# Early score groups for the maxima, and an expert stage that writes the output itself

## The chip, the cores and the metric

The kernel runs on 1 core of one Trainium2 chip. The time is the device time of one execution in microseconds; three runs of the kernel before gave 1327.92, 1330.22 and 1331.62, median 1330.22. Engines: PE is TensorE, PEld its weight loads, DVE is VectorE, ACT is ScalarE, POOL is GpSimd, SP is SyncE, which issues DMAs here. A "q" behind a name means the engine's sequencer.

## The reference

32 batches of 256 tokens with 128 features pass two blocks, each gated by a modulation `mod` per batch:

```python
ga, gb = ...            # gates, from silu(c) @ wmod, kept at least 0.25 in size
h = layernorm(x) * (1 + ca) + sa
x = x + ga * gated_linear_attention(h)
h = layernorm(x) * (1 + cb) + sb
x = x + gb * ffn(h)

def ffn(x):
    x = x + mla_attention(rmsnorm(x))        # 16 heads of 8, causal softmax
    return x + moe(rmsnorm(x))               # 4 experts, the largest logit takes the token
def moe(x):                                  # per token, its expert e
    return relu(x @ W1[e].T + b1[e]) @ W2[e].T + b2[e]     # hidden size 512
```

So the output of a token is `x + gb * (r + y)`: x after the first block, r the residual after the second attention, y its expert's output.

## The kernel before, in words

The first block (to about 405 us) isn't touched; it leaves x in SBUF (`x_res`) and the modulation in DRAM (`rowmod_dram`). Then `feed_forward` has three stages, each a loop over `turns` (L640): a few turns written out, a hardware loop of several turns a pass, a few written out. Every engine has its own program and its own queue of instructions in program order; semaphores join them.

**Batch stage** (turns -4 to 34, three a loop pass). In turn i each engine works on eight batches at different depths: NORM is batch i+4, PROJ i+3 (projections), STACK i+2 (q and k parts to DRAM and back, stacked), MAXI i+1 (row maxima of the scores), PROB i and LATE i-1 (exponentials and values), TAIL i-2 (output projection, second norm, gate logits), ROUTE i-3 (where each token's row goes). A turn has eight slots j; the order within a slot is written out by hand in each engine's `body`. In slot 0 TensorE does two groups of scores for exponentials (L1542), then `chains` (L1609): the placing matmuls of ROUTE (L1618 to L1621, which wait by `reader_before` for `on_ready`, VectorE's normalised output L1297 at the end of the turn before), the transposes of `on` and of `a1` (L1529), and then maxima group 0 and group 1 (L1578 to L1582). VectorE takes the maxima from PSUM (L1286), group 0 and 1 at the start of its slot 0 and 1, then `rest_of` (L1310), which waits for ScalarE's copy of the rotated keys (L1158), which waits for GpSimd's addition `rotated` (L1066). GpSimd's order around it: a causal mask (L1044) in every slot, in slot 6 the two indirect DMAs that scatter a batch's rows of 129 floats (normalised h and the token's number, tile `a2`) to `rows_dram` sorted by expert (L1113), in slot 7 the splitting of the maxima in three (L1053 to L1059), in slot 0 of the next turn `rotated`. The residual r is written over h in `r_res` (L1421). SP sends the parts (L944), the split maxima (L959, L967) and the stack loads (L977 to L980). Ahead of the first turn SP fills spare rows of `rows_dram` from `filler` (L928) and then loads the first modulation rows (L951).

**Plan** (L1454 to L1475): VectorE works out the table of tiles, 64 full ones plus up to 4: for each its first row and its expert. GpSimd scatters filler rows behind each region (L1120). SP waits for all scatters.

**Expert stage** (68 tiles of 128 sorted rows, four a loop pass). At turn i: SP reads tile i+3's row from the table and loads it (L996). TensorE transposes tile i+1 (L1730), does the second layer of tile i-2 (L1738, L1740) and the first layer of tile i (L1750, L1753). VectorE copies the weights of the tile's expert to fixed places: for tile i+1 the first layer's (L1483) and its bias (L1484), for tile i-1 the second layer's (L1495, L1496), each pair behind a read of the expert's number from the table (L921), and the token numbers of tile i (L1490), which wait for the scatter of tile i-4. ScalarE copies the transposed rows (L1239), applies ReLU (L1250) and copies the result (L1245); GpSimd scatters it to `y_dram` by token number (L1129).

**Output stage** (16 turns of two batches): SP loads y and the gate (L1007, L1011), VectorE does three operations of 128x512 (L1508, L1511, L1516), SP stores (L1015).

Of the kernel before, what the change touches and what calls it, by code (L numbers as in the profile page):

```python
# [7 lines left out]
F32 = mybir.dt.float32  # L8
# [643 lines left out]
BATCH_TURNS = (-4, 6, 27, B + 2, B, 3, 3)  # L652
TILE_TURNS = (-3, 4, SORTED_TILES - 4, SORTED_TILES + 1, SORTED_TILES, 4, 2)
OUT_TURNS = (-2, 2, B // 2 - 2, B // 2, B // 2, 2, 2)


def feed_forward_constants(nc, ctx, a):
# [31 lines left out]
    filler = sb("filler", [P, D + 2 * NE])  # L689
# [36 lines left out]
def feed_forward(nc, out, x_res, ident, mhalf, rowmod_dram, constants):  # L726
# [21 lines left out]
    with ExitStack() as ctx:  # L748
# [5 lines left out]
        def sem(name):  # L754
# [19 lines left out]
        xc = sb("xc2", [P, TB, D])  # L774
        mod_bc = sb("mod_bc", [P, 2, D])
        sqj = sb("sqj", [P, TB, D])
# [26 lines left out]
        sqk = sb("sqk", [P, TB, D])  # L803
# [3 lines left out]
        a2 = [sb(f"a2_{n}", [P, TB, D + 1]) for n in range(3)]  # L807
# [13 lines left out]
        past = sb("past", [P, NE, B * TB])  # L821
        tiles_of = sb("tiles_of", [P, NE])
        tile0 = sb("tile0", [P, NE])
        region_of = sb("region_of", [P, SORTED_TILES, NE])
        tiles_before = sb("tiles_before", [P, SORTED_TILES, NE])
        tile_f = sb("tile_f", [P, 5, SORTED_TILES])
        table = sb("table", [P, 2, SORTED_TILES], I32)

        w1_now = [pexp[:, 0, n * HID:(n + 1) * HID] for n in range(2)]
        w2_now = [o_sb[:, 2 * n:2 * n + 2, :].rearrange("p a (b d) -> p (a b) d", d=D) for n in range(2)]  # L830
        b1_now = [parts[0:96, n, :, :].rearrange("p x t -> p (x t)") for n in range(2)]
        b2_now = [parts[0:96, 2, n, 0:D] for n in range(2)]
# [3 lines left out]
        ys = [rt2[:, n // 2, n % 2 * D:(n % 2 + 1) * D] for n in range(4)]  # L836
        gat = [o_sb[:, 2 * n:2 * n + 2, :].rearrange("p b (t d) -> p b t d", t=TB) for n in range(2)]
        gate = [rt1[:, n, :].rearrange("p (b d) -> p b d", b=2) for n in range(2)]
        fin1, fin2, res = ([pexp[:, n, x * 2 * T:(x + 1) * 2 * T].rearrange("p (b t d) -> p b t d", b=2, t=TB)
                            for n in range(2)] for x in range(3))  # L840
        to = [sb(f"to{n}", [P, 1], U32) for n in range(4)]
# [12 lines left out]
        rows_dram = nc.dram_tensor("rows_dram", (NE * REGION + NE * P, D + 1), F32, kind="Internal").ap()  # L854
        y_dram = nc.dram_tensor("y_dram", (B * T + 2 * NE * P, D), F32, kind="Internal").ap()
# [4 lines left out]
        gb_in = [sem("gb_in0"), sem("gb_in1")]  # L860
# [9 lines left out]
        gat_in = [sem("gat_in0"), sem("gat_in1")]  # L870
# [4 lines left out]
        res_out = [sem("res_out0"), sem("res_out1")]  # L875
# [6 lines left out]
               "hidden_set": 2, "output_set": 2}  # L882
# [6 lines left out]
                 "xsTp xsT_ready hidden_set output_set hidT_mm hidT_ready y_mm ys_ready to_ready fin1_ready fin2_ready res_ready").split()  # L889
# [26 lines left out]
        LOAD, ROWS, HIDDEN, SECOND, OUTPUT, BACK = 3, 1, 0, -1, -2, -2  # L916
        GATHER = 2

        def row(cell, engine, most):

            return nc.values_load(cell, engines=(engine,), min_val=0, max_val=most)  # L921

        @block.sync
        def _(sp):
            sp.wait_ge(pool_set, FILLS)
            sp.wait_ge(w_set, 6)
            for x in range(NE):
                sp.dma_start(rows_dram[NE * REGION + x * P:NE * REGION + (x + 1) * P, :],  # L928
                             filler[:, NE + x:NE + x + D + 1]).then_inc(spare_out, 16)
# [17 lines left out]
            def body(i, on_):  # L947
# [21 lines left out]
                if on_(STACK):  # L969
# [20 lines left out]
            def tile_body(i, on_):  # L990
                if on_(LOAD):
# [4 lines left out]
                    sp.dma_start(xs[n.c % 4][:, :], rows_dram[bass.ds(at_row, P), :]).then_inc(tile_in[n.c % 4], 16)  # L996
# [6 lines left out]
            def out_body(i, on_):  # L1003
                if on_(GATHER):
                    s = i + GATHER
                    wait(sp, "fin1_ready", s + -2)
                    sp.dma_start(gat[s.par].rearrange("p b t d -> p (b t) d"),  # L1007
                                 y_dram[bass.ds(s.n * 2 * T, 2 * T), :].rearrange("(t p) d -> p t d", p=P))\
                      .then_inc(gat_in[s.par], 16)
                    wait(sp, "fin2_ready", s + -2)  # L1010
                    sp.dma_start(gate[s.par], rowmod_dram[bass.ds(s.n * 2, 2), 3, :].unsqueeze(0).broadcast_to([P, 2, D]))\  # L1011
                      .then_inc(gb_in[s.par], 16)
                if on_(0):
                    wait(sp, "res_ready", i)
                    sp.dma_start(out[bass.ds(i.n * 2, 2)].rearrange("b (t p) d -> p (b t) d", p=P),  # L1015
                                 res[i.par].rearrange("p b t d -> p (b t) d")).then_inc(res_out[i.par], 16)
            for n in range(4):
                sp.wait_ge(y_out[n], 16 * (SORTED_TILES // 4))
            turns(sp, out_body, *OUT_TURNS)
            for n in range(2):  # L1020
                sp.wait_ge(res_out[n], 16 * (B // 4))
# [112 lines left out]
        def _(act):  # L1134
# [38 lines left out]
            def body(i, on_):  # L1173
                for j in range(SLOTS):
# [4 lines left out]
                    if j == 0 and on_(PROJ):  # L1179
                        s = i + PROJ  # L1180
                        copied(s, "a1Tp", ("q_mm", s + -1), a1T[:, :], PS[:, MB, 0:T], "a1T_ready")
# [625 lines left out]
```

## Time and profile before

| | us |
|---|---|
| median of 3 runs | 1330.22 |
| the profiled execution | 1331.87 |
| its span, first to last instruction | 1330.1 |

| engine | busy us | share |
|---|---|---|
| TensorE | 1071.1 | 81% |
| VectorE | 969.3 | 73% |
| ScalarE | 643.7 | 48% |
| GpSimd | 656.1 | 49% |

The shares are means over stages with different limits. Forty slices of the span, tenths busy, show the stages: the batch stage runs from about slice 13 to 33, the expert stage from 34 to 38, the output stage is the last one and a half.

```profile
PE   3869999999952788888888888888888864999940
...
DVE  2759999999844777877877878878788623555547
ACT  2334645546411366656556566566566541444420
POOL 0542322322225476777677677777776553444420
PEclk9879999999985799999999999999999986999985
DMA  7100000000002643433434434434344201121138
```

### The profile page before, as it was taken

To read this page: it belongs to the slowest core of one execution; us is meant where nothing else is said; L and a number is where in the kernel's file an instruction comes from. 1 tells how busy PE (TensorE), PEld (TensorE's weight loads), DVE (VectorE), ACT (ScalarE), POOL (GpSimd) and SP (SyncE) were. 2 spreads that over 40 slices of the span, in tenths; PEclk is the share of its full clock that TensorE was granted. 3 is DMA by queue.
4 is the path that set the end of the run, shared out by engine and by line. 5 is a ranking of instruction groups with operands and counts; after the bars stand their busy time and mean duration, and the time that the engine had idled before them with its cause. 6 is when DMAs were issued, how large, how long until landed. Compare 5 with 4: busy or idle time off the path is not lost.

```text
span 1330.1 us, 33978 instructions
## 1 busy us (share of the span) xinstructions
PE 1071.1 (81%) x9664; PEld 765.5 (58%) x9664; DVE 969.3 (73%) x2464; ACT 643.7 (48%) x1553; POOL 656.1 (49%) x1056
## 2 busy tenths in 40 slices
PE   3869999999952788888888888888888864999940
PEld 1446566565641465656565565656566544999940
DVE  2759999999844777877877878878788623555547
ACT  2334645546411366656556566566566541444420
POOL 0542322322225476777677677777776553444420
PEclk9879999999985799999999999999999986999985
DMA  7100000000002643433434434434344201121138
GB/s 218 42 4 6 8 8 4 8 5 7 9 4 57 124 101 81 104 93 91 101 85 102 95 90 100 97 84 101 91 93 100 49 15 37 55 59 55 55 109 231
DMA packets 112773, 92.47 MB, mean 70 GB/s; under 512 B 12739, under 2 KB 104547, under 8 KB 109318
## 3 DMA queue, kind: packets, MB, share of 16 engines
q1 hardware_dynamic: 108358, 82.75, 26.1%
q0 software_dynamic: 4352, 8.96, 2.0%
q8 instruction: 30, 0.49, 0.2%
q14 instruction: 33, 0.27, 0.1%
HBM read 51.44 MB, written 39.44 MB: 68 GB/s over the span
## 4 chain that ended last, share of the span: by engine, by line
PE 18%; issue 14%; POOL 12%; DMA 9%; DVE 7%; ACT 7%; SPq 1%; POOLq 1%; ACTq 1%; DVEq 0%
PE PS L1753 5%; PE PS L1740 5%; ACT pexp L1146 4%; DMA qs<-negmax_dram 4%; POOL rt L1066 3%; POOL rows_dram L1113 2%; POOL pexp L1044 2%; DMA o_sb<-y_dram 1%; DVE nm L1286 1%; PE PS L1750 1%; PE PS L1542 1%; ACT parts L1158 1%; DMA parts_dram<-parts 1%; DMA negmax_dram<-nT 1%; DVE parts L1357 1%
## 5 line engine op out<-in xcount | busy, mean ns | idle before, releaser
L1286 DVE TENSOR_REDUCE nm<-PS 128x2 f32<-128x512 f32 (+1 forms) x384 | 255.4, 683 | 77.2 <-PE PS L1582 44.3
L1146 ACT ACTIVATE pexp<-PS 128x512 f32<-128x512 f32 x384 | 214.1, 593 | 115.7 <-PE PS L1542 71.7
L1044 POOL TENSOR_SCALAR_AFFINE_SELECT pexp<-pexp 128x512 f32<-128x512 f32 x256 | 163.3, 638 | 113.9 <-ACT pexp L1146 112.6
L1129 POOL DMA_INDIRECT y_dram<-rt,to x68 | 66.1, 972 | 104.7 <-ACT rt L1245 79.4
L1565 PE MATMUL PS<-pexp,v 128*32 128x256 f32 (+1 forms) x2048 | 110.4, 333 | 1.3 <-ACT o_sb L1152 0.9
L1590 PE MATMUL PS<-ks,qs 128*128 128x256 bf16 x512 | 99.1, 276 | 0.0
L1542 PE MATMUL PS<-qs,ks 128*128 128x256 bf16 x512 | 83.3, 278 | 12.5 <-DMA qs<-negmax_dram 11.5
L1585 PE MATMUL PS<-above_sb,ident_b 128*128 128x256 bf16 x256 | 71.6, 280 | 23.7 <-DVE nm L1286 20.7
L1565 PEld LDWEIGHTS PS<-pexp,v 128*32 128x32 f32 x2048 | 53.8, 109 | 45.3 <-issue 19.2
L569 PE MATMUL PS<-qg_bd,kg 128*128 128x512 f32 x128 | 63.3, 618 | 17.5 <-DVE sg L434 17.0
L1753 PE MATMUL PS<-pexp 128*128 128x128 f32 x544 | 76.9, 285 | 0.0
L1113 POOL DMA_INDIRECT rows_dram<-a,row_at x64 | 64.8, 1013 | 23.2 <-issue 20.0
L1740 PE MATMUL PS<-o_sb,pexp 128*128 128x128 f32 x544 | 75.2, 281 | 0.0
L222 POOL TENSOR_SCALAR ln_ve<-ln_mv 128x4 f32<-128x4 f32 x16 | 3.7, 229 | 143.6 <-DVE ln_mv L370 143.6
L1158 ACT ACTIVATE parts<-rt 128x256 bf16<-128x256 f32 x64 | 26.7, 417 | 96.8 <-POOL rt L1066 96.7
L1250 ACT ACTIVATE pexp<-PS 128x512 f32<-128x512 f32 x68 | 40.6, 597 | 59.8 <-PE PS L1753 47.3
L1483 DVE COPY pexp<-w 128x512 f32 x68 | 32.9, 483 | 49.7 <-PE PS L1753 33.0
L238 POOL TENSOR_TENSOR x_res<-x_res,yg 128x512 f32 (+1 forms) x16 | 20.3, 1270 | 98.3 <-DVE yg L406 98.3
L1753 PEld LDWEIGHTS PS<-pexp 128*128 128x128 f32 x544 | 67.5, 195 | 0.0
L1740 PEld LDWEIGHTS PS<-o_sb,pexp 128*128 128x128 f32 x544 | 66.1, 192 | 0.4
L1542 PEld LDWEIGHTS PS<-qs,ks 128*128 128x128 bf16 x512 | 40.4, 98 | 43.8 <-issue 20.0
L320 ACT ACTIVATE sq<-PS 128x1024 f32<-128x1024 f32 x16 | 16.4, 1026 | 100.3 <-PE PS L599 100.3
(235 smaller groups left out, 2910.2 us busy)
## 6 DMA issues: line engine op xcount, KB each, us to landing
parts_dram<-parts SPq DMA_DIRECT2D x64, 192.0 KB, 2.1
qs<-parts_dram SPq DMA_DIRECT2D x32, 384.0 KB
ks<-parts_dram SPq DMA_DIRECT2D x32, 384.0 KB
parts_dram<-parts SPq DMA_DIRECT2D x64, 128.0 KB, 1.8
pexp<-rows_dram SPq DMA_DIRECT2D x68, 64.5 KB, 1.8
mod_bc<-rowmod_dram SPq DMA_DIRECT2D x32, 128.0 KB
parts_dram<-parts SPq DMA_DIRECT2D x64, 64.0 KB, 1.5
o_sb<-y_dram SPq DMA_DIRECT2D x16, 256.0 KB, 4.0
```

The costliest lines, as they stand in the source:

```text
L569: pe.matmul(PS[:, AB[j], :], kg[:, j * P:(j + 1) * P], qg_bd[:, j, :, :].rearrange("p h t -> p (h t)"), start=True, stop=True).then_inc(S[ ...
L1044: pool.affine_select(out=buf, in_=buf, compare_op=ALU.is_ge, fill=0.0, base=0, pattern=[[0, 4], [1, P]], channel_multiplier=-1).then_inc(S ...
L1113: pool.indirect_dma_start(rows_dram[:, :], bass.IndirectOffsetOnAxis(row_at[:, t:t + 1], 0), a2[s.par][:, t, :], None).then_inc(rows_out, 16)
L1129: pool.indirect_dma_start(y_dram[:, :], bass.IndirectOffsetOnAxis(to[n.c % 4][:, 0:1], 0), ys[n.c % 4][:, :], None).then_inc(y_out[n.c % 4 ...
L1146: act.activation(pexp[:, hg % 2, x * 512:(x + 1) * 512], PS[:, PB[g % 2], :], ACT.Exp, scale=float(MD) ** -0.5).then_inc(S["prob_ready"], 1)
L1286: dve.tensor_reduce(to, PS[:, XB[g % 2], :].rearrange("p (h k) -> p h k", h=heads), AX.X, ALU.max, negate=True)\
L1542: mm = pe.matmul(bank[:, c * T:(c + 1) * T], k[:, 4 * hg + 2 * x + c, 0:P], q[:, 4 * hg + 2 * x + c, :], start=True, stop=True)
L1565: mm = pe.matmul(PS[32 * c:32 * c + 32, OB, o], v1[s.par][:, kt, rd, e, c, :], pexp[:, hg % 2, pr], start=(kt == 0 and e == 0), stop=(kt = ...
L1585: pe.matmul(bank.rearrange("p (h k) -> p h k", h=2)[:, :, P:2 * P], ident_b[:, :], above[:, :].unsqueeze(1).broadcast_to([P, 2, P]), start ...
L1590: mm = pe.matmul(bank[:, c * T:(c + 1) * T], q[:, h, P:2 * P], k[:, h, :], start=False, stop=True, skip_group_check=True)
L1740: mm = pe.matmul(bank, hidT[n.par][:, m, :], w2_now[n.par][:, m, :], start=False, stop=(m == HT - 1))
L1753: mm = pe.matmul(PS[:, HB[n.par], m * P:(m + 1) * P], w1_now[n.par][:, m * P:(m + 1) * P], xsT[n.par][:, :], start=False, stop=True, skip_ ...
```

## The change

Five edits; the first stands alone, the others belong together.

1. TensorE's slot 0 does the transposes of `a1`, then maxima groups 0 and 1, then placing and the transposes of `on`. ScalarE's copy of the transposed `a1` waits for `onTp` too.
2. A row of `a2`, `rows_dram` and `filler` has 513 floats: h, token number, residual r, gate gb, x. VectorE writes r into `a2`; SP adds two DMAs a batch (gate, x) for batch LATE, behind the stack loads. GpSimd waits for them and for r ahead of the scatter.
3. In the expert stage SP also loads the last three parts of a tile's rows. VectorE adds r to the second layer's result from PSUM and multiplies by the gate, GpSimd adds x and scatters straight to `out`; numbers past the last token are dropped by a bounds check. ScalarE's copy L1245 goes.
4. Both layers' weights are copied for tile i+1, the second layer's and the biases (now beside each other, one copy) into four buffers; in the loop the experts' numbers are read four at a load.
5. The output stage goes. Junk and table tiles move into tiles that are free by then.

```diff
+ROW = 4 * D + 1
+RES, GB, XR = D + 1, 2 * D + 1, 3 * D + 1
...
@@ SP, batch stage @@
+                if on_(LATE):
+                    s = i + LATE
+                    if not isinstance(s.n, int) or s.n > 2:
+                        sp.wait_ge(rows_out, 16 * TB * (s.n + -2))
+                    sp.dma_start(a2[s.par][:, :, GB:XR], rowmod_dram[bass.ds(s.n, 1), 3:4, :].broadcast_to([P, TB, D]))\
+                      .then_inc(gb_in[s.par], 16)
+                    sp.dma_start(a2[s.par][:, :, XR:ROW], x_res[:, bass.ts(s.n, TB), :]).then_inc(gb_in[s.par], 16)
...
@@ SP, expert stage @@
+                    sp.dma_start(rest[n.c % 4], rows_dram[bass.ds(rest_row, P), RES:ROW]).then_inc(rest_in[n.c % 4], 16)
...
@@ GpSimd @@
                         wait(pool, "row_at_ready", s)
                         wait(pool, "number_ready", s)
+                        wait(pool, "r_ready", s)
+                        pool.wait_ge(gb_in[s.par], 32 * (s.uses + 1))
...
+                    pool.tensor_tensor(ys[n.c % 4], gated[n.c % 4], rest[n.c % 4][:, 2 * D:3 * D], ALU.add)\
+                        .then_inc(S["ys_ready"], 1)
...
-                    pool.indirect_dma_start(y_dram[:, :], bass.IndirectOffsetOnAxis(to[n.c % 4][:, 0:1], 0),
-                                            ys[n.c % 4][:, :], None).then_inc(y_out[n.c % 4], 16)
+                    pool.indirect_dma_start(out_rows, bass.IndirectOffsetOnAxis(to[n.c % 4][:, 0:1], 0), ys[n.c % 4], None,
+                                            bounds_check=B * T - 1, oob_is_err=False).then_inc(y_out[n.c % 4], 16)
...
@@ VectorE, expert stage @@
+                        if i.c % 4 == 0:
+                            experts["turn"] = four_rows(table[0:1, 1, bass.ds(n.n, 4)], mybir.EngineType.DVE, NE - 1)
+                        e_hid = experts["turn"][i.c % 4]
...
+                    wait(dve, "y_mm", n + -4)
+                    dve.tensor_copy(b_now[n.c % 4], bias3[:, bass.ds(e_hid * (HID + D), HID + D)]).then_inc(S["hidden_set"], 1)
+                    dve.tensor_copy(w2_now[n.c % 4], w2[:, bass.ds(e_hid * HT, HT), :]).then_inc(S["output_set"], 1)
...
+                if on_(BACK):
+                    n = i + BACK
+                    wait(dve, "y_mm", n)
+                    dve.wait_ge(rest_in[n.c % 4], 16 * (n.k + n.c // 4 + 1))
+                    dve.tensor_tensor(prod[n.c % 4], PS[:, YB[n.par], 0:D], rest[n.c % 4][:, 0:D], ALU.add)\
+                       .then_inc(S["prod_ready"], 1)
...
+                    dve.tensor_tensor(gated[n.c % 4], prod[n.c % 4], rest[n.c % 4][:, D:2 * D], ALU.mult)\
+                       .then_inc(S["gated_ready"], 1)
...
@@ TensorE, batch stage @@
                     if j == 0:
-                        chains(i, on_, j)
-                    for g in MAXIMA[j][:1] if on_(MAXI) else ():
+                        inputs_T(i, on_)
+                    for g in (MAXIMA[j] if j == 0 else MAXIMA[j][:1]) if on_(MAXI) else ():
                         scores_for_max(i + MAXI, g)
-                    if j > 0:
-                        chains(i, on_, j)
-                    for g in MAXIMA[j][1:] if on_(MAXI) else ():
+                    chains(i, on_, j)
+                    for g in MAXIMA[j][1:] if on_(MAXI) and j > 0 else ():
                         scores_for_max(i + MAXI, g)
```

`inputs_T` is the part of `chains` that transposes `a1` (L1627 to L1630), moved out of it unchanged.

## Rows read from the trace of the kernel before

**Rows 1.** Busy time by stretch: microseconds busy (instructions), granted TensorE clock, DMA share.

```profile
700.00:900.00 200.00, 171.96 (x1797) 120.65 (x1796) 160.52 (x443) 121.49 (x346) 143.08 (x266) 1.00 0.41 94
1118.00:1284.00 166.00, 160.04 (x1495) 154.09 (x1492) 89.25 (x335) 70.90 (x203) 66.12 (x68) 0.99 0.18 53
1284.00:1330.00 46.00, 0.00 (x0) 0.00 (x0) 32.76 (x48) 0.00 (x0) 0.00 (x0) 0.52 0.80 228
```

**Rows 2.** Chain of waits, 726 to 734 us: start, duration, what.

```profile
728.86 0.96 POOL rows_dram L1113
...
731.60 0.73 POOL rt L1066
...
732.35 0.42 ACT parts L1158
```

**Rows 3.** Timeline, 726 to 734 us: start, duration, instruction, idle before it.

```profile
726.40 0.63 POOL L1044 TENSOR_SCALAR_AFFINE_SELECT pexp<-pexp 128x512 f32<-128x512 f32 x1 [0.27 <-ACT pexp L1146]
...
728.62 0.61 PE L1542 MATMUL PS<-qs,ks 128*128 128x256 bf16 x4
...
730.01 0.17 PE L1618 MATMUL PS<-pick,before_sb 128*128 128x8 bf16 x1 [0.78 <-DVE on L1297]
...
731.25 1.29 DVE L1286 TENSOR_REDUCE nm<-PS 128x4 f32<-128x512 f32 x2 [1.39 <-PE PS L1582]
...
732.80 0.43 DVE L1310 TENSOR_TENSOR rr<-rt,parts 128x256 f32<-128x256 f32 x1 [0.26 <-ACT parts L1158]
```

**Rows 4.** The line L1618: durations min/median/max in ns, first and last start, waits.

```profile
L1618 PE MATMUL PS<-pick,before_sb x32: 166/166/214, 505.5 to 1102.6; 128*128 128x8 bf16 x32
...
  DVE on L1297: 23.7, 30
```

**Rows 5.** DMA issues of the whole span: count, KB each, median us to landing.

```profile
pexp<-rows_dram SPq DMA_DIRECT2D x68, 64.5 KB, 1.8
...
o_sb<-y_dram SPq DMA_DIRECT2D x16, 256.0 KB, 4.0
...
y_dram<-rt,to POOLq DMA_INDIRECT x68, 2.3
...
rows_dram<-a,row_at POOLq DMA_INDIRECT x64, 2.4
```

**Rows 6.** The wait helper's line L898 on GpSimd's sequencer, 700 to 760 us.

```profile
L898 POOLq EVENT_SEMAPHORE  x18: 17/17/43, 701.8 to 759.8; - x18
```

**Rows 7.** Chain of waits, 403 to 412 us.

```profile
406.86 4.12 DMA mod_bc<-rowmod_dram
```

**Rows 8.** Timeline, 1180 to 1192 us.

```profile
1181.44 0.22 PE L1738 MATMUL PS<-parts,one 96*128 96x128 bf16 x1
...
1187.35 0.28 ACT L1245 ACTIVATE rt<-PS 128x128 f32<-128x128 f32 x1 [0.47 <-PE PS L1740]
...
1188.42 1.04 POOL L1129 DMA_INDIRECT y_dram<-rt,to  x1 [1.38 <-ACT rt L1245]
...
1188.47 0.22 PE L1738 MATMUL PS<-parts,one 96*128 96x128 bf16 x1
...
1190.75 0.22 PE L1738 MATMUL PS<-parts,one 96*128 96x128 bf16 x1
```

**Rows 9.** VectorE's instructions by form, 700 to 759.5 us: busy us, mean ns.

```profile
L1421 DVE TENSOR_TENSOR r_res<-r_res,PS 128x256 f32 x3 | 1.2, 404 | 0.0
```

**Rows 10.** GpSimd's instructions by form, same stretch.

```profile
L1066 POOL TENSOR_TENSOR rt<-rt 128x256 f32<-128x256 f32 x6 | 4.4, 726 | 0.4 <-issue 0.4
...
L1055 POOL TENSOR_TENSOR nr<-nm,nparts 128x32 f32<-128x32 f32 x3 | 0.7, 245 | 0.2
```

**Rows 11.** Chain of waits, 1278 to 1331 us.

```profile
1280.37 0.29 ACT rt L1245
...
1281.70 2.24 DMA y_dram<-rt,to
```

**Rows 12.** The line L1350: durations min/median/max in ns.

```profile
L1350 DVE CAST row_at<-rowf x32: 168/169/637, 511.0 to 1103.5; 128x2 uint32<-128x2 f32 x32
```

More of the change, by code:

```diff
@@ L802, in feed_forward @@
         onT = sb("onT", [P, T])
-        sqk = sb("sqk", [P, TB, D])
         s2 = sb("s2", [P, TB])
@@ L835, in feed_forward @@
         xsT = [pexp[:, 0, 2 * HID + (2 + n) * D:2 * HID + (3 + n) * D] for n in range(2)]
[L836 to L841, printed above, removed]
+        rest = [free[1][:, n * 3 * D:(n + 1) * 3 * D] for n in range(4)]
+        prod = [free[2][:, n * D:(n + 1) * D] for n in range(4)]
+        gated = [free[2][:, (4 + n) * D:(5 + n) * D] for n in range(4)]
+        ys = [free[2][:, (8 + n) * D:(9 + n) * D] for n in range(4)]
+        to = [free[2][:, 12 * D + 8 * n:12 * D + 8 * n + 1].bitcast(U32) for n in range(4)]
         PS = ctx.enter_context(nc.psum_tensor("PS2", [P, 8, 512], F32))
@@ L859, in feed_forward @@
         mod_in = sem("mod_in")
-        gb_in = [sem("gb_in0"), sem("gb_in1")]
+        gb_in = [sem(f"gb_in{n}") for n in range(3)]
+        rest_in = [sem(f"rest_in{n}") for n in range(4)]
         rows_out = sem("rows_out")
@@ L995, in tile_body @@
                     at_row = row(table[0:1, 0, bass.ds(n.n, 1)], mybir.EngineType.SP, NE * REGION + (NE - 1) * P)
-                    sp.dma_start(xs[n.c % 4][:, :], rows_dram[bass.ds(at_row, P), :]).then_inc(tile_in[n.c % 4], 16)
+                    sp.dma_start(xs[n.c % 4][:, :], rows_dram[bass.ds(at_row, P), 0:D + 1]).then_inc(tile_in[n.c % 4], 16)
+                if on_(REST):
+                    n = i + REST
+                    rest_row = row(table[0:1, 0, bass.ds(n.n, 1)], mybir.EngineType.SP, NE * REGION + (NE - 1) * P)
+                    wait(sp, "ys_ready", n + -4)
+                    sp.dma_start(rest[n.c % 4], rows_dram[bass.ds(rest_row, P), RES:ROW]).then_inc(rest_in[n.c % 4], 16)
             sp.wait_ge(plan, PLANNED)
@@ L1125, in tile_body @@
                     n = i + BACK
+                    wait(pool, "gated_ready", n)
+                    if not isinstance(n.n, int) or n.n >= 4:
+                        pool.wait_ge(y_out[n.c % 4], 16 * (n.k + n.c // 4))
+                    apart(pool)
+                    pool.tensor_tensor(ys[n.c % 4], gated[n.c % 4], rest[n.c % 4][:, 2 * D:3 * D], ALU.add)\
+                        .then_inc(S["ys_ready"], 1)
                     wait(pool, "to_ready", n)
@@ L1158, in part, with squares @@
                 act.activation(parts[:, a, x, :], src[:, x, :], ACT.Copy).then_inc(S[done], 1)
-            def squares(s, ready, used, junk, sums, done):
+            def squares(s, ready, used, junk, tile_of, sums, done):
                 wait(act, ready, s)
@@ L1607, in back_rows, with inputs_T @@
                 mm.then_inc(S["OT_mm"], 1)
+            def inputs_T(i, on_):
+                s = i + PROJ
+                if on_(PROJ):
+                    wait(pe, "a1_ready", s)
+                    reader_before(i, on_, ("lg_ready", TAIL - 1), ("la_ready", PROJ - 1))
+                    chain_T(lambda t: a1[:, t, :], MB, 0, D, "a1Tp")
             def chains(i, on_, j):
```

140 lines of the change are left out of this document (49 added, 91 removed).

## The prediction

> **What bounds the kernel now.** I read the page's slices and busy shares first, then busy time by stretch [rows 1]. The last 46 us (1284 to 1330) have TensorE, ScalarE and GpSimd empty: this is the output stage, which reads y back, adds, multiplies, adds and stores. The expert stage (1118 to 1284) has TensorE busy for 160 of 166 us. In the batch stage (from about 437 to 1100, a sample in rows 1) TensorE is busy 86%, VectorE 80%, GpSimd 72%; nobody is full, so the order of waits decides and not a busy share.
>
> For one turn of the batch stage I then read the chain of waits [rows 2] against the timeline of the same eight microseconds [rows 3]. The timeline shows what catches the eye: TensorE idle 0.78 us ahead of the placing matmuls (L1618), which wait for VectorE's normalised output, and VectorE idle 1.39 us just behind that output, because the score groups 0 and 1 are queued behind TensorE's wait. In 30 turns this wait takes 23.7 us [rows 4]. But the chain that ends last does not pass there. It goes through GpSimd's second row scatter, its mask and its splitting of the maxima (L1044, L1053 to L1059), its addition L1066, ScalarE's copy L1158, then VectorE's L1310 [rows 2]. GpSimd last waited for another engine (ScalarE's exponentials) ahead of 726.40 and then works on to the end of L1066 at 732.33, and VectorE, with both early maxima done at 732.54, still waits 0.26 us for ScalarE's copy [rows 3].
>
> **The change part by part.** All sums start from the profiled span, 1330.1 us.
>
> *The reorder.* Today TensorE ends the exponentials' scores at 729.23 [rows 3], waits, and does placing, both transposes and groups 0 and 1. Afterwards it does input transposes and both groups in the wait, so VectorE's two maxima end about 1.2 us earlier, near 731.3. Behind them VectorE's queue holds L1310, which needs the copy that ends at 732.77. So VectorE's idle time moves from ahead of the maxima to behind them, and TensorE's idle time moves to its next wait for a maximum. What is late next is GpSimd's addition, which no part of the reorder moves. ScalarE's copy of the transposed inputs now waits for the output transposes too; ScalarE is idle 0.9 us after it anyway (it waits for L1066 until 732.35), so that costs nothing. Bounds: 23.7 us gained if the wait were on the path, nothing lost. I take nothing for the steady turns, because the chain decides between the two, and 0.8 us gained once in a turn of the fill or drain, where GpSimd has less to do.
>
> *Wider rows in the batch stage.* A scattered row grows from 516 to 2052 bytes (h, number, residual, gate, x). Of DMAs the stage issues two more per batch on SP (gate broadcast, x copy, 256 KB together), placed after the stack loads, where SP next waits for query parts that hang on GpSimd's other addition of the turn; I take nothing for them (if SP had no such wait, two issues of 0.4 us, the size of its others). The scatters move 4 times the bytes but are 128 rows each as before. GpSimd's own time per scatter stands on the chain twice a turn (0.96 us for the second one) [rows 2]. I keep it at 0.96; ends: no change, or time in proportion to bytes (a rival below). Landing grows: a 64.5 KB load lands in 1.8 us, a 256 KB one in 4.0 [rows 5]; if a scatter's 2.4 became 4.0 it would land at 732.9 and be waited for only in VectorE's next writing of row numbers, over 2 us later. The two new waits of GpSimd ahead of the scatters, residual and gate, are met long before; behind them stand, on GpSimd, both scatters, the mask, the split and L1066, all on the chain. A semaphore instruction of GpSimd takes 0.043 us at most [rows 6]; with the register work for its count of the same size, two waits are at most 0.15 us a turn, and none where the sequencer runs ahead of the engine. I take 0.08. In 32 turns: +2.6 us (0 to 4.8).
>
> *Start.* The four spare-row stores open the batch stage, and the load of the first modulation rows behind them lands after 4.12 us, on the chain [rows 7]. They grow by 786 KB. At the 228 GB/s that the output stage reached [rows 1] that is 3.4 us; part is hidden in the landing latency. I take +2.5 (0 to 3.4).
>
> *From batch to expert stage.* SP waits for the last pad scatters. With the landing growth of rows 5 the last one costs +1.0 (0 to 2.2).
>
> *Expert stage.* TensorE sets the pace now: the second layer's first matmuls start at 1181.44, and three and four tiles on at 1188.47 and 1190.75 [rows 8], so four tiles take 9.31 us, 2.328 a tile, and the last, undisturbed, 2.28. The rest is TensorE waiting for second-layer weights that VectorE copied late; after the change they are copied three tiles ahead and in four buffers, so a loss of 0.05 a tile goes (-3.1 us in 64 tiles). VectorE is busy 89 of 166 us [rows 1], 1.3 a tile; it loses seven of eight table reads per four tiles and gains a bias addition from PSUM and a gate product of 128x128. Its 128x256 addition from PSUM takes 0.40 [rows 9]; half the columns make about 0.27 each, so 1.85 a tile with the two, still under 2.28. ScalarE loses a 0.28 us copy. SP gains a 196 KB load per tile, two tiles ahead of its use.
>
> The tight place is GpSimd. It now adds x itself. Its additions take 0.245 us for 32 columns and 0.726 for 256 [rows 10], so 0.45 for 128. Then it waits for its own result before the scatter, and a scatter starts 0.79 us after what it waited for (ScalarE's end at 1187.63, the scatter at 1188.42) [rows 8] and takes 0.96. Per tile 0.45 + 0.79 + 0.96 = 2.20, against TensorE's 2.28. There is also a loop through landing: VectorE writes a tile's row numbers only when the scatter of four tiles before has landed, and the product for two tiles before stands behind that. Row numbers to product done about 0.83, then 0.1, the addition 0.45, start 0.79, landing 2.3 to 2.4 [rows 5] and, with 196 KB a tile more traffic, say 2.5: 4.67 us per two tiles, 2.34 a tile. So the loop takes back what TensorE gains. I take 2.34 instead of 2.328 for 66 tiles: +0.8 us (ends: -3.1, and +22 in a rival).
>
> *Tail.* Today the last output copy of ScalarE starts at 1280.37 and the last y scatter lands 2.24 us after 1281.70, at 1283.94 [rows 11]. After it: tile 66's product at about 1280.1, addition to 1280.55, scatter from 1281.35 to 1282.3, tile 67's addition to 1282.75, scatter from 1283.55, landed near 1285.85. So +1.9 (1.3 to 3).
>
> *The output stage goes.* 1330.1 - 1283.94 = 46.2 us, whole: nothing follows the last scatter.
>
> Sum: -46.2 + 1.9 + 0.8 + 1.0 + 2.5 + 2.6 - 0.8 = -38.2. Span 1291.9; the profiled execution took 1331.87, so 1293.7 under the profiler; the median of the three runs stood 1.65 lower, so I forecast 1292 us.
>
> *The port.* VectorE's cast of two row numbers takes 0.169 us mostly and 0.637 at worst [rows 12] : something holds it up now and then. The Trainium skill (SBUF — State Buffer, "SBUF: two separate sides") says that VectorE in a two-port mode, or with two SBUF inputs, and GpSimd take a shared port pair by exclusive lock, each for a whole instruction. By that rule the new GpSimd addition can stand behind a VectorE weight copy, once a tile; that is a rival with its own time below.
>
> **The rivals.**
>
> A. The reorder pays in full: TensorE's queue, not GpSimd's, is what carries from turn to turn. For: TensorE is 86% busy and its 0.78 us idle recurs in every turn. Against: rows 2 and VectorE's 0.26 us wait. 1292 - 23 = 1269. 20%.
>
> B. GpSimd becomes the bound of the expert stage, by the port lock or by longer landings. If its addition waits for one weight copy of the size that the held cast shows (0.637 - 0.169 = 0.47 us) per tile, a tile takes 2.20 + 0.47 = 2.67: (2.67 - 2.34) x 66 = +22, so 1314. For: only 0.08 us of slack on GpSimd, none in the landing loop. Against: VectorE has finished its product when GpSimd's addition starts, and waits for TensorE then. 23%.
>
> C. The wide scatter costs GpSimd time by its bytes. At four times 0.96 us, each of 64 scatters takes 2.9 us more on the chain, +184 us: 1476. It decides from 38 / 64 = 0.6 us more per scatter, where the gain is used up. For: no row shows a wide scatter. Against: 512-byte and 516-byte scatters take the same. The Trainium skill (DMA: Bandwidth & Descriptors, "Why a DMA increments its semaphore by 16 and not by 1") has one descriptor move one contiguous run; by that a scatter keeps its count of descriptors, and its time, at any width. No row here shows it. 6%.
>
> **How the numbers follow.** The forecast case has 51% and by its own terms 1284 to 1300. Low end: A, 1266; high end: B with a little more, 1318. Below lies part of A, above C and a B with both causes, together about 2 in 10. About 0.3% (4 us) is what a measurement of this kernel tells from no change; only C reaches it from below: faster 0.93, same 0.01, slower 0.06.
>
> **What would show it.** Right: no work behind the last scatter; GpSimd's chain unbroken up to L1066's place, VectorE idle over 1 us ahead of L1310's place and not behind the normalised output; the placing matmuls, 597.1 us from first to last today [rows 4], within 6 us of that; tiles 2.28 to 2.40 apart; the first modulation load landing later than 4.12. Wrong: that distance shorter by 15 us or more (A); tiles over 2.45 apart with GpSimd's addition as releaser (B); scatters over 1.1 us (C).

## The result and the profile after

The changed kernel takes 1355.23 us (median of 4 runs, 1353.16 to 1356.09) against 1330.34 (4 runs, 1327.92 to 1331.62): ratio 1.0182, 95% interval 1.0168 to 1.0197. The medians differ by 25 us to the slower side where 38 us less was forecast. Its profiled span is 1353.4 us.

The page's slices:

```profile
span 1353.4 us, 34288 instructions
...
PE   3869999999943798988888888888888854888885
...
DVE  2769999999843787877787787877887523555554
...
POOL 0532232332234476767767667767676542655554
...
DMA  7100000000004554654554554655555313333332
```

The empty end of the old page is gone, as wanted, but TensorE, at 9 in the expert stage before, is at 8. The rows from which each part of the span can be measured, by line (durations min/median/max in ns, first and last start in us):

```profile
L1304 DVE TENSOR_TENSOR rt<-PS,rope_sb x64: 678/682/692, 425.2 to 1040.4; 128x512 f32<-128x512 f32 x64
...
L1623 PE MATMUL PS<-pick,before_sb x32: 166/169/214, 509.4 to 1113.0; 128*128 128x8 bf16 x32
...
L1730 PE MATMUL PS<-ident_sb,pexp x68: 272/273/447, 1135.7 to 1333.0; 128*128 128x128 f32 x68
...
L1738 PE MATMUL PS<-ks,one x68: 215/221/315, 1142.0 to 1339.8; 96*128 96x128 bf16 x68
...
L1017 SPq EVENT_SEMAPHORE  x2: 17/22/28, 1346.0 to 1348.4; - x2
...
L749 POOLq DRAIN  x1: 7169/7169/7169, 1346.0 to 1346.0; - x1
```

The kernel before has the same rows at 419.6 (first rotation, its L1303), 505.5 and 1102.6 (placing, [rows 4]), 1116.3 and 1273.0 (transposes, its L1730), 1122.3 and 1279.2 (second layer, its L1738), and its span of 1330.1. So the 23.3 us of span come out as:

| stretch | before | after | change | forecast |
|---|---|---|---|---|
| start to first rotation | 419.6 | 425.2 | +5.6 | +2.5 |
| first rotation to last placing matmul | 683.0 | 687.8 | +4.8 | +1.8 |
| last placing to first tile's transposes | 13.7 | 22.7 | +9.0 | +1.0 |
| first to last tile's transposes | 156.7 | 197.3 | +40.6 | +0.8 |
| last tile's transposes to the end | 57.1 | 20.4 | -36.7 | -44.3 |

Every term is worse than forecast. Together they miss it by 61.5 us, of which 39.8 lie in the expert stage. The third stretch varies from one profile to another: seven others with the same code there show 25.2 to 26.6 us where this one shows 22.7.

What engines waited for in the expert stage (1142 to 1340 us: in all, times, longest):

```profile
POOL qs L1128 <- DVE qs L1511: 44.6, 30, 20.2
DVE qs L1501 <- DMA out<-qs: 43.8, 36, 2.6
POOL out L1133 <- issue: 42.3, 47, 2.5
DVE pexp L1492 <- issue: 38.0, 15, 2.6
...
PE PS L1750 <- DVE ks L1494: 23.4, 14, 2.3
```

TensorE's first layer (L1750) waits for VectorE's bias copy (L1494). VectorE waits at two places: for the landing of a scatter ahead of its token numbers (L1501), and for nothing that the profile names ahead of its weight copy (L1492), up to 2.6 us. The timeline shows one wait of each kind, with GpSimd's chain around them:

```profile
1218.88 0.15 DVE L1501 CAST qs<-pexp 128x1 uint32<-128x1 f32 x1 [0.41 <-DMA out<-qs]
...
1219.38 0.29 DVE L1511 TENSOR_TENSOR qs<-qs 128x128 f32<-128x128 f32 x1
...
1220.66 0.47 POOL L1128 TENSOR_TENSOR qs<-qs 128x128 f32<-128x128 f32 x1
...
1221.99 0.99 POOL L1133 DMA_INDIRECT out<-qs  x1 [0.86 <-issue]
...
1222.20 0.43 DVE L1492 COPY pexp<-w 128x512 f32 x1 [2.54 <-issue]
...
1223.28 0.38 PE L1750 MATMUL PS<-one,ks 96*128 96x128 bf16 x4 [1.42 <-DVE ks L1494]
```

The 2.54 us are the read of four experts' numbers and its register work, which count as no engine's busy time. Their rows (the line of the four-number read in the kernel after, 1150 to 1330 us; then that of the single read in the kernel before, 1150 to 1270 us):

```profile
L922 DVEq FUSED_REGOPS  x56: 183/186/190, 1159.9 to 1319.0; - x56
...
L922 DVEq TENSOR_LOAD <-qs x14: 960/968/1065, 1158.9 to 1317.1; - x14
```

```profile
L921 DVEq FUSED_REGOPS  x165: 64/190/190, 1150.1 to 1269.4; - x165
...
L921 DVEq TENSOR_LOAD <-table x104: 297/303/450, 1149.8 to 1270.0; - x104
```

Four numbers at a load cost 0.97 us and four times 0.19, in one piece; one costs 0.30 and 0.19, and there were two a tile.

TensorE's granted clock is a rival cause that this trace can judge. Six times in the stage, each time behind an idle of some 2 us ahead of L1750, it stands for 3.0 to 3.5 us at half (1.2 instead of 2.4 GHz). Here is one, first the stretch with its clock (0.50), then TensorE's instructions around it:

```profile
1211.50:1214.50 3.00, 3.00 (x16) 2.94 (x16) 2.70 (x10) 0.77 (x2) 1.59 (x2) 0.50 0.18 57
```

```profile
1210.93 0.41 PE L1750 MATMUL PS<-one,ks 96*128 96x128 bf16 x4 [1.96 <-DVE ks L1494]
...
1211.15 2.01 PE L1753 MATMUL PS<-pexp 128*128 128x128 f32 x8
...
1215.07 1.11 PE L1753 MATMUL PS<-pexp 128*128 128x128 f32 x8
```

The eight matmuls take 2.01 us instead of 1.11. But it hardly lengthens the stage. From one four-number read's weight copy (L1492) to the next it takes 12.10 to 12.48 us in the five loop passes with such a stretch (mean 12.26) and 11.83 to 12.65 in the eight without (mean 12.12). By these means the six stretches cost about 1 us together, an estimate. In the run with single reads below the clock never falls in this stage.

### The profile page after: what moved, and what is told of

It is laid out like the page before. It is cut to its first block and busy times, and to the rows that moved or that the text cites. A ratio compares the mean times of both kernels' runs of the same rounds, so it can differ in the third digit from the quotient of the medians.

```text
span 1353.4 us, 34288 instructions
## 1 busy us (share of the span) xinstructions
PE 1091.5 (81%) x9664; PEld 778.6 (58%) x9664; DVE 955.9 (71%) x2484; ACT 618.9 (46%) x1485; POOL 706.6 (52%) x1124
## 5 line engine op out<-in xcount | busy, mean ns | idle before, releaser
L1254 ACT ACTIVATE pexp<-PS 128x512 f32<-128x512 f32 x68 | 40.6, 597 | 149.2 <-PE PS L1753 149.2
L1133 POOL DMA_INDIRECT out<-qs x68 | 72.0, 1059 | 60.4 <-issue 43.1
L1540 PE MATMUL PS<-qs,ks 128*128 128x256 bf16 x512 | 86.8, 280 | 19.9 <-DMA qs<-negmax_dram 18.0
L1753 PE MATMUL PS<-pexp 128*128 128x128 f32 x544 | 81.9, 298 | 0.0
L1740 PE MATMUL PS<-ks,pexp 128*128 128x128 f32 x544 | 79.5, 292 | 0.0
L1162 ACT ACTIVATE parts<-rt 128x256 bf16<-128x256 f32 x64 | 26.6, 416 | 101.9 <-POOL rt L1062 101.9
L1753 PEld LDWEIGHTS PS<-pexp 128*128 128x128 f32 x544 | 72.1, 206 | 0.0
L1740 PEld LDWEIGHTS PS<-ks,pexp 128*128 128x128 f32 x544 | 70.4, 202 | 0.8
L1128 POOL TENSOR_TENSOR qs<-qs 128x128 f32<-128x128 f32 x68 | 44.7, 658 | 45.8 <-DVE qs L1511 44.6
L1311 DVE TENSOR_TENSOR rr<-rt,parts 128x256 f32<-128x256 f32 x64 | 26.7, 418 | 52.9 <-ACT parts L1162 52.9
```

What stands on the lines that cost most here:

```text
L1133: pool.indirect_dma_start(out_rows, bass.IndirectOffsetOnAxis(to[n.c % 4][:, 0:1], 0), ys[n.c % 4], None, bounds_check=B * T - 1, oob_is_e ...
L1540: mm = pe.matmul(bank[:, c * T:(c + 1) * T], k[:, 4 * hg + 2 * x + c, 0:P], q[:, 4 * hg + 2 * x + c, :], start=True, stop=True)
L1740: mm = pe.matmul(bank, hidT[n.par][:, m, :], w2_now[n.c % 4][:, m, :], start=False, stop=(m == HT - 1))
L1753: mm = pe.matmul(PS[:, HB[n.par], m * P:(m + 1) * P], w1_now[n.par][:, m * P:(m + 1) * P], xsT[n.par][:, :], start=False, stop=True, skip_ ...
```

## The experiments

All are timed against the kernel before on the same chip. "Distance" is from the first to the last second-layer matmul (L1738 [rows 8] and its counterparts): 156.9 us before, 197.8 after. It comes from the one profiled execution of each run, the ratio from all of them.

**The reorder alone.** TensorE's and ScalarE's part of the diff, put on the kernel before.

> The kernel before, with only TensorE's reorder of slot 0 and ScalarE's wait for the output transposes; rows, expert stage and output stage as before. Theory N (GpSimd's chain carries from turn to turn, the reorder only moves VectorE's idle time): first to last placing matmul 597 us as before, within 2, and the time within 2 us of 1330. Theory A (the wait of 0.78 us a turn was on the path): distance about 575, time about 1307. Theory S (the reorder itself makes the turns longer, because ScalarE's copy now stands behind the output transposes): distance 600 to 604, time 1333 to 1337.

Measured: ratio 1.0017 (1.0008 to 1.0026), placing matmuls 504.4 to 1103.9, so 599.5 us. That is between N and S, nearer to S; theory A falls. The reorder brings nothing and costs some 2 us.

**Three parts of the expert stage, one at a time, on the kernel after.**

```diff
...
-                        if i.c % 4 == 0:
-                            experts["turn"] = four_rows(table[0:1, 1, bass.ds(n.n, 4)], mybir.EngineType.DVE, NE - 1)
-                        e_hid = experts["turn"][i.c % 4]
+                    e_hid = row(table[0:1, 1, bass.ds(n.n, 1)], mybir.EngineType.DVE, NE - 1)
```

> The kernel after, with the experts' numbers read one at a load in the loop too. Theory R (the read of four numbers, some 2.5 us of VectorE at once every four tiles, is what the slack of the weight buffers can't cover): second-layer matmuls of the first to the last tile from 197.8 us to about 165, time about 1322. Theory L (the loop through the landing of the scatter, at which VectorE's cast of token numbers waits, is the bound): the distance stays over 190, as the loop has the same members, and time 1348 to 1356.

```diff
+                if on_(-1):
+                    n = i + -1
...
+                    dve.tensor_copy(to[n.c % 4][:, :], xs[n.c % 4][:, D:D + 1]).then_inc(S["to_ready"], 1)
```

> The kernel after, with VectorE's cast of token numbers done one tile later and behind the gate product, so that no product stands behind the wait for a landing. Theory L (landing loop): tiles 2.4 to 2.5 apart, distance 197.8 to about 165, time about 1322. Theory R (read of four numbers): the stall of some 2.5 us every four tiles stays, distance over 185, time over 1340. If the two need each other, the distance falls by less than half, to 180 or so.

```diff
-                    pool.tensor_tensor(ys[n.c % 4], gated[n.c % 4], rest[n.c % 4][:, 2 * D:3 * D], ALU.add)
+                    dve.tensor_tensor(ys[n.c % 4], gated[n.c % 4], rest[n.c % 4][:, 2 * D:3 * D], ALU.add)
```

> The kernel after, with the addition of x on VectorE instead of GpSimd; GpSimd only scatters. Theory G (GpSimd's own chain of addition 0.47 to 0.97, start 0.86 and scatter 0.99 is the bound, with the port lock in it): distance 197.8 to about 160, time about 1317. Theory L: the loop loses GpSimd's addition or its excess over VectorE's, 0.2 to 0.6 us per two tiles, so 7 to 20 us: distance 178 to 191, time 1335 to 1348. Theory R: unchanged within 3 us.

Measured: single reads, ratio 1.0080 (1.0065 to 1.0096), distance 176.1. Later numbers, 1.0307 (1.0291 to 1.0323), distance 209.3. VectorE adds, 1.0141 (1.0126 to 1.0157), distance 188.9. So the read of four numbers at once carried 22 of the 41 us of distance, two thirds of what theory R gave it. In time it is 14 us, from 1.0182 to 1.0080: the profile of that run is 8.5 us longer ahead of this stage, where the two kernels are the same. VectorE's waits for a landing, 43.8 us in the kernel after, went mostly with the read (1150 to 1327 us of this run):

```profile
DVE qs L1496 <- DMA out<-qs: 12.1, 30, 1.5
```

With VectorE adding, the distance lies where theory L had it and far from theory G's 160; the time is over both. The later numbers failed for a reason that no theory had: SP's load of a tile's rows waits for the numbers of the tile in that buffer, and TensorE then waited for loads (1150 to 1350 us of that run):

```profile
PE PS L1730 <- DMA pexp<-rows_dram: 31.7, 37, 1.8
```

**Numbers behind the product, in the same turn**, with single reads; and then the addition on VectorE on top.

> The kernel after with single reads, and with the cast of token numbers behind the product and gate operations of the same turn, not a tile later as in the run before (there the load of rows, which waits for the numbers, became late). Theory L+R (the two add): once both are gone, GpSimd's own chain is next, addition 0.47 to 0.97, start 0.86, scatter 0.99: 2.34 to 2.5 a tile, distance 157 to 168, time 1314 to 1326. Theory R alone: as single reads alone, 2.63 a tile, 176 us, time 1343. Theory LD (loads of rows behind the numbers bind here too): 180 us or more.

> As the run before, with the addition of x on VectorE too. Theory G: GpSimd's 1.3 a tile leaves TensorE the bound, 2.28 to 2.34 a tile, distance 153 to 157, time 1310 to 1315. If the addition on GpSimd cost nothing once the other two are gone: the same distance as the run before within 2 us. If VectorE, with 0.3 and a wait for itself more a tile, becomes the bound: over the run before by 5 us or more.

Measured: 1.0021 (1.0010 to 1.0031), distance 174.0; then 1.0086 (1.0069 to 1.0103), distance 184.3. Taking VectorE's product out from behind the landing gained 2 us of distance, and it took away nearly all of the 12.1 us of waits for landings that single reads had left. And the addition on VectorE, worth 9 us of distance on the kernel after, now costs 10, which is the case in which VectorE is the bound. Both point to VectorE; the next group of runs tests it. One tile of the first of these two runs, VectorE's timeline, and below it two rows of the table read's line on VectorE's sequencer (1229.5 to 1230.9 us):

```profile
1228.34 0.43 DVE L1487 COPY pexp<-w 128x512 f32 x1 [0.88 <-PE PS L1748]
...
1228.68 0.32 DVE L1489 COPY ks<-bias 96x640 bf16 x1
...
1228.92 0.42 DVE L1490 COPY ks<-w2e 128x512 f32 x1
...
1229.25 0.28 DVE L1495 TENSOR_TENSOR qs<-PS,qs 128x128 f32<-128x128 f32 x1
...
1229.64 0.29 DVE L1500 TENSOR_TENSOR qs<-qs 128x128 f32<-128x128 f32 x1
...
1229.85 0.14 DVE L1507 CAST qs<-pexp 128x1 uint32<-128x1 f32 x1
...
1230.66 0.43 DVE L1487 COPY pexp<-w 128x512 f32 x1 [0.67 <-PE PS L1748]
...
L918 DVEq TENSOR_LOAD <-qs x1: 303/303/303, 1229.9 to 1229.9; - x1
...
L918 DVEq SEQ_ASSERT  x1: 23/23/23, 1230.4 to 1230.4; - x1
```

From copy to copy it is 2.32 us, the shortest of this stretch and already over TensorE's 2.28; the tiles before it took 2.47 and 2.54, and the one in which a loop pass ends 3.17. In the last 0.67 the table is read and its number checked. The profile puts that idle time down to TensorE's first layer (its buffer is overwritten here), which the wait also names and which ended at about 1230.0; the register work ran to 1230.4 and beyond.

**VectorE's order, and a longer loop.** Weight copies behind product and numbers, so that the read runs while the engine still copies; then eight tiles a pass, TensorE's old order, and the spare-row stores moved to turns 29 to 32 (a run with the last two alone stands first).

> As the run before, with TensorE's old order of slot 0 (and without ScalarE's wait), and the four stores of spare rows at the end of the batch stage instead of ahead of its first load. If the terms of start and order add: first rotation at 419.6 to 420.5 as before instead of 425 to 427, placing matmuls 2.3 us closer together, time 6 to 9 us under the run before, so 1302 to 1308. If the wide stores collide with the last batches' transfers: the gain of the start comes back between the last placing matmul and the first tile.

> The run with single reads and numbers behind the product, and now VectorE's weight copies for the next tile behind the product, gate and numbers operations too; the read of the expert's number stays ahead of them, so that it runs in the sequencer while the engine still copies the weights of the turn before. Theory V (VectorE's own sequence of one tile, 2.32 to 2.47 us from copy to copy with 0.82 us of table read and register work standing open in it, plus 0.7 once a loop pass, is the bound at 2.6 a tile): some 0.4 us a tile less, down to TensorE's or GpSimd's 2.34, distance 174 to 157-162, time 1336 to 1319-1325. Theory G (GpSimd's chain and its port lock is already the bound): distance 170 to 176. Rival: the weight copies now come too late for TensorE's first layer, distance over 176.

> As the run before, with eight tiles a loop pass instead of four, TensorE's old order of slot 0 and the spare-row stores at the end of the batch stage. The loop's end cost VectorE 0.7 us a pass, so 15 passes to 7: 0 to 5 us where VectorE binds; the start 9 us and the order 1 to 2 us, as the run with both showed. Together 10 to 16 us under the run before: 1305 to 1314, under the kernel before.

Measured: 1.0012 (1.0002 to 1.0022), 9.6 us under the run that it builds on, with the first rotation at 416.4 instead of 425.9 and the same distance, 184.2. Copies behind: 1.0026 (1.0015 to 1.0037), distance 176.5 where theory V had 157 to 162. The gap of the table read closed, but copies now stood behind the wait for a landing (9.7 us in 24 times, 1160 to 1280 us). So this run doesn't show that VectorE's queue holds what is left. All together: **0.9906 (0.9890 to 0.9923)**, 1319.51 us against 1332.66, distance 169.2. It is the first version that beats the kernel before; the longer loop was not run by itself.

**Eight buffers for token numbers, then GpSimd's order, then SP's.**

```diff
...
-                        dve.wait_ge(y_out[n.c % 4], 16 * (2 * n.k + n.c // 4))
-                    dve.tensor_copy(to[n.c % 4][:, :], xs[n.c % 4][:, D:D + 1]).then_inc(S["to_ready"], 1)
...
+                        dve.wait_ge(y_out[n.c % 4], 16 * (2 * n.k + n.c // 4 - 1))
+                    dve.tensor_copy(to[n.c % 8][:, :], xs[n.c % 4][:, D:D + 1]).then_inc(S["to_ready"], 1)
```

> The best so far (single reads, numbers and weight copies behind the product, eight tiles a pass, old order, late spare stores) with eight buffers for token numbers, so that VectorE's cast waits for the scatter of eight tiles before and not of four. Theory L (in that kernel VectorE waited 10.6 us in 18 times for a landing, with the weight copies behind it): distance 169.3 to 156-162, time 1319.5 to 1306-1313. Theory P (port lock: VectorE's bias copy 0.76 instead of 0.32 where GpSimd adds, and VectorE's own 2.3 a tile): the distance stays over 165.

> The run with eight buffers for numbers, and GpSimd's addition for tile n+1 put ahead of the scatter of tile n. Theory G (by now GpSimd is full: addition 0.47, 0.86 until its own scatter starts, scatter 1.0 to 1.3, 2.46 in sum against 2.485 a tile measured): the 0.86 shrinks to the 0.30 that stands between scatters back to back, GpSimd needs 1.9 a tile, and the distance falls from 166.5 to 155-160, time 1318.5 to 1307-1312. Rival D (the load of residual, gate and x, for which VectorE waited 22 us in 120, binds): the distance stays over 163.

> As the run before, with SP's load of residual, gate and x ahead of its load of tile n+3's rows in each turn. If D is true beside G: distance 3 to 8 us less than the run before. If only G: within 1.5 us of it.

Measured: 0.9906 (0.9890 to 0.9923), distance 166.5; 0.9883 (0.9867 to 0.9900), 166.6; 0.9886 (0.9869 to 0.9902), 167.1. None reached what its theory gave. The eight buffers left the ratio as it was, and the profile with 166.5 is of an execution of 1314.49 us where the median is 1318.50. In that run GpSimd's chain is closed, with no wait in it but the 0.86 us from its addition to its scatter:

```profile
1223.32 0.47 POOL L1129 TENSOR_TENSOR qs<-qs 128x128 f32<-128x128 f32 x1
...
1224.65 1.13 POOL L1134 DMA_INDIRECT out<-qs  x1 [0.86 <-DVE qs L1494]
...
1225.81 0.47 POOL L1129 TENSOR_TENSOR qs<-qs 128x128 f32<-128x128 f32 x1
```

That is 2.49 us a tile, which is also the pace of TensorE in this run (166.5 us in 67 tiles). Yet with the addition ahead of the scatter before it the start gap fell to 0.2 to 0.4, GpSimd idled, and the distance did not move. Nor did it with the loads first, which took VectorE's 15.8 us of waits for them away. What holds 2.49 is open: in the last run VectorE waits for TensorE (26.0 us in 41 times, 1160 to 1280 us), TensorE for hardly anything named (2.1 us in 7 times for its loads is the most).

**The batch stage.** Wide rows without SP's two loads; narrow rows with them; neither; and on the kernel before the shared tiles and the residual in `a2` by themselves.

> The kernel after without SP's two DMAs a batch for the gate and x (these columns of a row hold ones, so the output lacks gate and x), and without GpSimd's wait for them; the scatters are as wide. Theory P (these two DMAs, through SP's order or traffic, make the turns longer): placing matmuls from 603.6 us to about 599.5, that of the reorder alone, time 4 us less. Theory W (the wide scatters' landing, or the wait of GpSimd, does it): distance stays 603 to 608.

> The kernel after with rows of 129 floats scattered and stored as before; the expert stage loads its residual, gate and x, the same bytes, from one fixed place (so the output lacks them), and everything else is as after, SP's two loads a batch and GpSimd's waits with them. Theory W (the wide rows make the batch stage longer by their landing, and the start and the transition by their bytes): first rotation 425.2 to 420, placing matmuls 603.6 to 599.5 apart, last pad scatter to first expert transposes 12.7 to 5.4, time 16 us less. Theory P' (GpSimd's waits or SP's two loads make the turns longer): the distance stays at 603 to 606.

> The kernel after with both taken away: narrow scatters (expert stage's rest from one fixed place) and no gate and x loads in the batch stage (the output lacks residual, gate and x). Theory E (either traffic alone makes the turns 4 us longer in sum, both together no more): placing matmuls 599.5 us apart, as with the reorder alone. Theory O (neither has to do with it; something in the combination of the other edits does): 602 to 604.

> The kernel before with only the tile sharing of the batch stage's norm: GpSimd scales xn in place (VectorE's next xn then waits for the whole of GpSimd's scaling and addition, not for the first of the two) and ScalarE's squares go to a1 (with their wait for a1's transposes). Theory J (the sharing, an edit that the prediction gave no cost, is what the turns lost beside the reorder): placing matmuls 597.2 to 600-603 apart, time 3 to 6 us more. Theory Z (all these waits are met long before): 596 to 598 and the time within 2 us.

> The kernel before with the residual written to further columns of a2 (a row scattered is as narrow as before; the output stage reads the old r_res, so the output lacks the second attention), with what hangs on it: VectorE's residual addition waits for the scatters of three batches before, ScalarE's squares read a2, GpSimd's scatters wait for the residual. Theory Q (this, by GpSimd's wait with three queued engine steps behind it, is what the turns lost): 597.2 to 600-603. Theory Z: 596 to 598.

Measured, as placing distance: 603.3, 603.3, 602.2, 596.7 and 597.0 us; ratios 1.0187 (1.0170 to 1.0204), 1.0080 (1.0063 to 1.0097), 1.0031 (1.0019 to 1.0044), 0.9994 (0.9983 to 1.0005), 1.0017 (1.0004 to 1.0029). Narrow rows settle the start (first rotation at 419.5) and the transition (14.7 us from the last placing matmul to the first transposes instead of 22.7), as expected. Of the turns they settle little: seven runs with exactly the batch stage of the kernel after had 603.6 to 608.7, mean 606, so a single profile can't resolve 2 us. From that mean the reorder is about 2.4, the two traffics together about 3.8, and some 3 us have no owner; sharing and residual, each alone, moved nothing in it (the residual's run is 1.5 us slower in the median). In time SP's two loads cost nothing beside wide rows (1.0187 against 1.0182) and 6.5 us beside narrow ones (1.0080 against 1.0031), of which the placing distance shows 1; the rest is open too.

Two things about VectorE's writing of row numbers changed as well. With the reorder the cast of [rows 12] takes 0.53 us at the median instead of 0.17, in every run that has the reorder and in none without. And it waits for the landing of wide scatters, 9.5 us in 5 times instead of 0.8 once; with narrow rows 0.6. Both from the kernel after:

```profile
L1351 DVE CAST row_at<-rowf x32: 168/534/544, 513.3 to 1115.6; 128x2 uint32<-128x2 f32 x32
...
  DMA rows_dram<-a,row_at: 9.5, 5
```

Whether either lengthens the turns was not tried.

**The output stage alone.**

> The kernel before without its output stage (y lies in DRAM as before, one batch of x is stored to the output and the rest of it is not written). As the prediction had it, nothing follows the last landing of a scatter: span 1284 us, 46 less. Theory T (GpSimd's last instruction, a drain of 7.4 us that began at 1281.2 and that the output stage covered, now ends the program): the span is 1288.5 to 1289.5, 41 less, and the drain is its last long row.

Measured: 1292.20 us against 1333.53, ratio 0.9686 (0.9669 to 0.9702): 41.3 us. The row that ends this run:

```profile
L748 POOLq DRAIN  x1: 7392/7392/7392, 1283.4 to 1283.4; - x1
```

The last scatter started at 1283.9, SP saw it land at 1286.1, and the span ended 4.9 us later, at 1291.0. Theory T.

## Why the prediction was wrong, step by step

**The expert stage, the step that failed.** The prediction saw two tight places, GpSimd's chain and the loop through the landing, and priced a tile at 2.34. The step that failed is VectorE's sum, "1.85 a tile with the two, still under 2.28". It added busy times. In VectorE's queue a table read (0.30), its register work (0.19 and small ones) and a wait for its own result (0.11) stand in series with them, and one tile takes 2.32 at best even with single reads. "It loses seven of eight table reads per four tiles" took for a saving what made one piece of 2.54 us. The prediction counted the second layer's weights, copied three tiles ahead; behind the gap stand the first layer's too, copied only one tile ahead, and it is for their bias that TensorE waited 23.4 us. Reading one at a load again gave 22 of 41 us.

The rest is in part argued. By the profiled distances the landing gave 2.1 and 2.7 us in the two runs that took it away (the second of these shows in no ratio), VectorE's order with the longer loop 4.8 together (the order alone lost 2.5), and 9.6 came back in no run. That VectorE's queue holds these too is likely from its 2.32, not shown.

GpSimd's chain was 2.20 a tile in the prediction. Back to back it took 2.35 at the end of the stage: 0.47, then 0.86 instead of 0.79, then 0.99 instead of 0.96, and 0.03. So it had no slack under 2.28 either.

**Rival B** had the right sign, 1314, and not the right cause or size. GpSimd's addition took 0.95 to 0.97 instead of 0.47 in 26 of 68 tiles (row L1128: 444/472/974), 0.19 us a tile on average and not the rival's 0.47. One of these starts while VectorE copies weights:

```profile
1217.82 0.32 DVE L1494 COPY ks<-bias 96x640 bf16 x1
...
1217.83 0.96 POOL L1128 TENSOR_TENSOR qs<-qs 128x128 f32<-128x128 f32 x1 [0.32 <-DVE qs L1511]
...
1218.05 0.42 DVE L1495 COPY ks<-w2e 128x512 f32 x1
```

That agrees with the exclusive lock on the shared ports of which the Trainium skill tells (SBUF — State Buffer, "SBUF: two separate sides"). But moving that addition away gained only 9 us of 41, and lost 10 once the read was mended. The 23% for it were too few: the prediction had itself found 0.08 us of slack on GpSimd and none in the loop.

**The output stage goes: 46.2 was 41.3.** "Nothing follows the last scatter" is wrong by GpSimd's drain, 7.2 to 7.4 us from the end of its program, about 4.9 past the last landing. The output stage had hidden it. It was in the trace of before, in a row that counts as no busy time:

```profile
L748 POOLq DRAIN  x1: 7394/7394/7394, 1281.2 to 1281.2; - x1
```

**The tail, +1.9, was +3.8** (second layer's last matmul to last landing: 1279.2 to 1284.0 before, 1339.8 to 1348.4 after, 8.6 against 4.8). GpSimd's last scatters stood 2.35 to 2.42 us apart.

**The start, +2.5, was +5.6; the transition, +1.0, was +9.0.** Both are mostly bytes that the prediction named, as the run with narrow rows shows. GpSimd waited 8.9 us for the first modulation load instead of 4.0; the cap of 3.4 us rested on the rate of another stage. For the transition the prediction took the landing growth of one transfer. But six wide scatters follow each other, 1.58 MB, and the last landed 9.6 us after its issue (1123.00 to 1132.6) instead of 2.4. That is 7.2 us; the rest came ahead of it, where VectorE's last row numbers waited for earlier scatters.

**The batch stage, +1.8, was +4.8.** The claim on rows 2 and 3 held: taking the idle time of rows 4 away gained nothing, and VectorE's idle moved behind the maxima (ahead of L1311 48.6 us in 27 waits). That the reorder costs nothing was off by 2.4 us. That SP's two loads, the wait for wide landings and the other edits cost nothing was off by what is left, in part without an owner. Placing matmuls are 603.6 apart, not within 6 of 597.1. Rival A is out by the reorder alone.

**Rival C is out.** A scatter of 2052-byte rows takes GpSimd 0.974 us at the median where one of 516 took 0.971. That agrees with what the prediction concluded from one descriptor for each contiguous run (the Trainium skill, DMA: Bandwidth & Descriptors, "Why a DMA increments its semaphore by 16 and not by 1"):

```profile
L1111 POOL DMA_INDIRECT rows_dram<-a,row_at x64: 956/974/1218, 527.9 to 1117.9; - x64
```

## What to carry to other kernels

Cost an engine by its queue from one instruction to the same one a turn later, with table reads, register work, waits for itself and the loop's end in it; that its busy time fits under the bound is not enough. Merging small reads trades several short gaps for one long one, and the long one must fit the slack of the next thing in the queue. Before a last stage is removed, look at what it hides, sequencer rows at the program's end included; and when a long wait is taken away, expect what its engine was short of, not the length of the wait.

## What was not expected of the hardware

- A read of four table cells took VectorE's sequencer 0.97 us, a read of one 0.30; each number then cost 0.19 us of register work.
- GpSimd's drain at the end took 7.39 and 7.17 us in the two kernels, 4.9 and 5.0 us past the last landing where nothing hid it.
- A scatter that waits for GpSimd's own addition starts 0.86 us after it; with the addition done a tile earlier, mostly after 0.2 to 0.4.
- After the last wide scatters of the transition the wait for them ended at 1132.6, though hardly a packet moved after 1127. The DMA view of 1127 to 1133 us:

```profile
DMA packets 4, 0.00 MB, mean 0 GB/s; under 512 B 4, under 2 KB 4, under 8 KB 4
```

  What they waited for wasn't tried.
